# Row sums of slot attention: from a transpose and a DMA broadcast to a matmul with ones on all partitions

### Which function is being tuned?

```python
for _ in range(NUM_ITERS):                                   # 3
    sn = rmsnorm(slots, slot_norm_w)
    q_proj = sn @ Wq.T
    scores = jnp.einsum('bkd,bmd->bkm', q_proj, k_proj) * SCALE
    attn = jax.nn.softmax(scores, axis=-2)                   # over the slots
    attn = attn / (jnp.sum(attn, axis=-1, keepdims=True) + EPS)   # row sums over the context
    updates = jnp.einsum('bkm,bmd->bkd', attn, v_proj)
    slots = gru_cell(updates, slots, ...)
```

### What does the change do?

The row sums are formed on all partitions at once. ScalarE and VectorE split `racc` into a high and a low part, chunk by chunk; TensorE multiplies a 128x128 matrix of ones (stationary) with both; ScalarE copies the result back into `racc`, adding epsilon; VectorE takes the reciprocal of 128x512 in place, four times per iteration. The narrow matmuls, the transpose and the DMAs go.

```diff
-        def row_sums(it):
-            pe.wait_ge(racc_done, it * MT + MT)
-            pe.wait_ge(drained, it * 2 * MT + 2 * MT)
-            for i in range(NT):
-                c, k = i // TPC, i % TPC
-                ins = nc.tensor.matmul(quad0[:, 2, i:i + 1], racc[:, c % 2, c // 2, k * P:(k + 1) * P],
-                                       ones[:, 0:1], start=True, stop=True)
-            ins.then_inc(rs_pe, 1)
-
-        def turn_rinv(it):
-            pe.wait_ge(rinv_known, it + 1)
-            nc.tensor.transpose(quad0[0:NT, 3, 0:P], rinv_col[:], g.ident[:]).then_inc(rturn_pe, 1)
+        def row_sums(c, it):
+
+            pe.wait_ge(rsum_lo, it * NC + c + 1)
+            if c == 0:
+                pe.wait_ge(drained, it * 2 * MT + 2 * MT)
+            if c >= 2:
+                pe.wait_ge(rsum_taken, it * NC + c - 1)
+            bank = quad0[:, 2 + c % 2, :]
+            nc.tensor.matmul(bank, ones_r[:], racc_hi[c][:], start=True, stop=False)
+            nc.tensor.matmul(bank, ones_r[:], racc_lo[:, c % 2, c // 2, :], start=False, stop=True).then_inc(rs_pe, 1)
...
             for t in range(AHEAD, MT):
                 pair(t, 2, it)
-                if t == 5:
-                    row_sums(it)
-                if t == 7:
-                    turn_rinv(it)
-            pe.wait_ge(rinv_turned, it + 1)
+                if t in (9, 11):
+                    row_sums(t - 9, it)
+                    row_sums(t - 8, it)
+            pe.wait_ge(rsum_taken, it * NC + NC)
...
-        def rinv_copy(it):
-            act.wait_ge(rturn_pe, it + 1)
-            if it:
-                act.wait_ge(rinv_stored, it * 16)
-            nc.scalar.activation(rinv_rows[:], quad0[0:NT, 3, 0:P], ACT.Copy).then_inc(rinv_turned, 1)
+        def high_sums(c, it):
+            act.wait_ge(racc_done, it * MT + MT)
+            act.wait_ge(pair_pe, it * PAIRS + pair_no(LAST, 1) + 1)
+            nc.scalar.activation(racc_hi[c][:], racc[:, c % 2, c // 2, :], ACT.Copy).then_inc(rsum_hi, 1)
+
+        def take_sums(c, it):
+            act.wait_ge(rs_pe, it * NC + c + 1)
+            nc.scalar.activation(racc[:, c % 2, c // 2, :], quad0[:, 2 + c % 2, :], ACT.Copy, bias=EPS_ATTN
+                                 ).then_inc(rsum_taken, 1)
...
             for t in range(AHEAD, MT):
                 high_part(t, 2, it)
-                if t == 8:
-                    rinv_copy(it)
+                if t in (6, 7):
+                    high_sums(2 * t - 12, it)
+                    high_sums(2 * t - 11, it)
+                if t in (11, 12):
+                    take_sums(2 * t - 22, it)
+                    take_sums(2 * t - 21, it)
...
-        def rinv(it):
-            dve.wait_ge(rs_pe, it + 1)
-            nc.vector.tensor_scalar(rsum[:], quad0[:, 2, 0:NT], EPS_ATTN, None, ALU.add)
-            dve.drain()
-            nc.vector.reciprocal(rinv_col[:], rsum[:]).then_inc(rinv_known, 1)
+        def low_sums(c, it):
+            dve.wait_ge(rsum_hi, it * NC + c + 1)
+            at = racc[:, c % 2, c // 2, :]
+            nc.vector.tensor_tensor(racc_lo[:, c % 2, c // 2, :], at, racc_hi[c][:].bitcast(F32), ALU.subtract
+                                    ).then_inc(rsum_lo, 1)
+
+        def rinv(c, it):
+            dve.wait_ge(rsum_taken, it * NC + c + 1)
+            nc.vector.reciprocal(racc[:, c % 2, c // 2, :], racc[:, c % 2, c // 2, :])
+            dve.drain()
 
         def u_sums(c, it):
-            dve.wait_ge(rinv_here[c], 16 * (it + 1))
             dve.wait_ge(pair_pe, it * PAIRS + pair_no(LAST, c) + 1)
...
                 low_part(t, 2, it)
-                if t == 6:
-                    rinv(it)
+                if 7 <= t < 7 + NC:
+                    low_sums(t - 7, it)
...
             for t in range(MT):
                 low_part(t, 3, it)
+                if t in (0, 2, 5, 9):
+                    rinv((0, 2, 5, 9).index(t), it)
                 if t in (0, 3, 7):
                     u_sums((0, 3, 7).index(t), it)
...
-            sp.wait_ge(rinv_turned, it + 1)
-            for c in range(NC):
-                if it:
-                    sp.wait_ge(rinv_here[c], 16 * it)
-            sp.dma_start(rinv_dram.rearrange("(t p) -> t p", p=P), rinv_rows[:]).then_inc(rinv_stored, 16)
-            sp.wait_ge(rinv_stored, 16 * (it + 1))
-            for c in range(NC):
-                sp.dma_start(racc[:, c % 2, c // 2, :], rinv_dram[chunk(c)].partition_broadcast(P)
-                             ).then_inc(rinv_here[c], 16)
```

More of the change, by code:

```diff
@@ L530, in attention @@
     u_lo = [place(f"u_lo{c}", [P, DH, CW], F32R, u_at[c] + DH * CW * 4) for c in range(NC)]
-    rinv_rows = g.tiny("rinv_rows", [NT, P])
-    rinv_dram = nc.dram_tensor("rinv", (S,), F32).ap()
-    rinv_here = g.semaphores(*(f"rinv_here{c}" for c in range(NC)))
+    racc_hi = [place(f"racc_hi{c}", [P, CW], F32R, spot(c // 2, c % 2)) for c in range(NC)]
+    racc_lo = place("racc_lo", [P, 2, 2, CW], F32R, g.racc_at)
+    ones_r = g.tiny("ones_r", [P, P], F32R)
     t_r = place("t_r", [P, 2, CW], F32, spot(1, 6))
@@ L543, in attention @@
     n_diag = place("n_diag", [P, TPC, P], F32, g.ring_at + RING * CW * 4 + DH * CW * 4)
-    rsum = g.c_ssq
-    rinv_col = g.c_rstd
-    (
-        score_pe, drained, nmax, exped, rz_done, scaled, hi_done, lo_done, pair_pe, racc_done, rs_pe, rinv_known,
-        rturn_pe, rinv_turned, rinv_stored, u_done, u_hi_done, u_lo_done, hn_pe, r_pe, z_pe, xn_pe, tr_done, tz_done,
+    (
+        score_pe, drained, nmax, exped, rz_done, scaled, hi_done, lo_done, pair_pe, racc_done, rs_pe, rsum_hi,
+        rsum_lo, rsum_taken, ones_done, u_done, u_hi_done, u_lo_done, hn_pe, r_pe, z_pe, xn_pe, tr_done, tz_done,
         n_in_done, n_done, half_done, hn_read, h_done, h_hi_done, h_lo_done, sq_done, ss_pe, ss_read, ndiag_done,
@@ L553, in attention @@
         "score_pe", "drained", "nmax", "exped", "rz_done", "scaled_e", "hi_done", "lo_done", "pair_pe", "racc_done",
-        "rs_pe", "rinv_known", "rturn_pe", "rinv_turned", "rinv_stored", "u_done", "u_hi_done", "u_lo_done", "hn_pe",
+        "rs_pe", "rsum_hi", "rsum_lo", "rsum_taken", "ones_done", "u_done", "u_hi_done", "u_lo_done", "hn_pe",
         "r_pe", "z_pe", "xn_pe", "tr_done", "tz_done", "n_in_done", "n_done", "half_done", "hn_read", "h_done",
@@ L707, in gates @@
             product(2, 1, g.wih_hi, g.wih_lo, m_u, False, True).then_inc(z_pe, 1)
+        pe.wait_ge(ones_done, 1)
         for it in range(ITERS):
@@ L783, in rstd_copy @@
                                  ).then_inc(rstd_done, 1)
+        nc.scalar.activation(ones_r[:], ones[:], ACT.Copy).then_inc(ones_done, 1)
         for it in range(ITERS):
```

### Where does the old version spend its time?

One profiled execution on the slowest core, in us unless ns is written; L12 is line 12 of the kernel. 1 busy time (PEld: TensorE's weight loads), 2 busy tenths in 40 slices (PEclk: granted clock), 3 DMA queues, 4 the chain that ended last, 5 costly groups with the idle time before them and its releaser, 6 DMA issues.

```text
span 1300.8 us, 20171 instructions
## 1 busy us (share of the span) xinstructions
PE 1219.6 (94%) x7359; PEld 1070.6 (82%) x7359; DVE 900.7 (69%) x1696; ACT 681.6 (52%) x1089; POOL 194.5 (15%) x210
## 2 busy tenths in 40 slices
PE   3789999999999999999999999998999999999992
PEld 3668878887887888788778799998999999999992
DVE  6637765666877566687775774656777877877874
ACT  4537653334766333476643233335676776766750
POOL 3200002520000152000026400072000000000045
PEclk9889999999999999999999999999999999999996
DMA  9100000000000000000103000027677777777854
GB/s 310 32 1 1 1 1 33 1 1 1 1 1 1 33 1 1 1 1 1 66 33 97 1 1 9 2 99 226 198 222 223 231 228 226 233 218 225 248 156 148
DMA packets 57153, 114.14 MB, mean 88 GB/s; under 512 B 5997, under 2 KB 34526, under 8 KB 57054
## 3 DMA queue, kind: packets, MB, share of 16 engines
q1 hardware_dynamic: 52846, 104.44, 25.9%
q0 software_dynamic: 3072, 8.39, 2.1%
q10 hardware_dynamic: 1136, 0.02, 0.0%
HBM read 96.29 MB, written 16.54 MB: 87 GB/s over the span
## 4 chain that ended last, share of the span: by engine, by line
PE 76%; DVE 6%; POOL 4%; ACT 4%; issue 3%; DMA 1%; DVEq 0%; POOLq 0%; SPq 0%; ACTq 0%
PE quad L105 24%; PE quad L106 24%; PE quad L107 24%; POOL expert_in L1865 2%; DVE ring_lo L868 2%; POOL y_high L1858 1%; PE quad L643 1%; DVE racc L878 1%; ACT E L751 1%; PE quad L659 1%; ACT E L757 1%; ACT ring_hi L746 1%; PE quad L1406 1%; DVE E L848 1%; PE quad L651 1%
## 5 line engine op out<-in xcount | busy, mean ns | idle before, releaser
L1551 ACT ACTIVATE act_g<-quad 128x256 f32<-128x256 f32 x216 | 82.5, 382 | 146.8 <-PE quad L107 144.6
L105 PE MATMUL quad<-h_hi,a_hi 128*128 128x256 f32 x480 | 138.9, 289 | 7.6 <-DVE a_lo L1075 3.1
L106 PE MATMUL quad<-h_hi,a_lo 128*128 128x256 f32 x480 | 136.4, 284 | 0.0
L1613 DVE TENSOR_TENSOR hid<-act_g,quad 128x256 f32<-128x256 f32 x216 | 90.3, 418 | 66.5 <-PE quad L107 62.9
L107 PE MATMUL quad<-h_lo,a_hi 128*128 128x256 f32 x480 | 136.1, 284 | 0.0
L868 DVE TENSOR_TENSOR ring_lo<-E,ring_hi 128x512 fp32r<-128x512 f32 (+1 forms) x156 | 107.0, 725 | 33.1 <-ACT ring_hi L746 33.0
L105 PE MATMUL quad<-ring_hi,v_hi 128*128 128x512 f32 (+1 forms) x312 | 125.4, 402 | 4.2 <-DVE ring_lo L868 4.0
L751 ACT ACTIVATE E<-E,neg_max 128x2048 f32<-128x2048 f32 (+1 forms) x39 | 78.4, 2009 | 94.2 <-DVE neg_max L857 94.2
L105 PE MATMUL quad<-h_hi,k_hi 128*128 128x512 f32 (+1 forms) x312 | 124.9, 400 | 1.8 <-PEq L308 0.9
L106 PE MATMUL quad<-ring_hi,v_lo 128*128 128x512 f32 (+1 forms) x312 | 124.0, 398 | 0.0
L107 PE MATMUL quad<-ring_lo,v_hi 128*128 128x512 f32 (+1 forms) x312 | 123.6, 396 | 0.0
(11 more groups left out here) (278 smaller groups left out, 3327.3 us busy)
## 6 DMA issues: line engine op xcount, KB each, us to landing
w_raw<-in_w SPq DMA_DIRECT2D x138, 512.0 KB, 4.5
expert_in<-zeros SPq DMA_DIRECT2D x2, 2432.0 KB, 19.1
ex_rows<-expert_in SPq DMA_DIRECT2D x17, 256.0 KB, 4.5
expert_out<-y_rows SPq DMA_DIRECT2D x16, 256.0 KB, 3.4
racc<-rinv SPq DMA_DIRECT2D x12, 256.0 KB, 3.7
a_raw<-in_w SPq DMA_DIRECT2D x6, 512.0 KB, 4.9
x_rows<-in_x SPq DMA_DIRECT2D x4, 512.0 KB, 5.4
ctx_rows<-in_ctx SPq DMA_DIRECT2D x3, 512.0 KB, 10.7
```

The lines of the kernel that those rows point to most:

```text
L105: nc.tensor.matmul(dst, w_hi, m_hi, start=start, stop=False)
L106: nc.tensor.matmul(dst, w_lo, m_hi, start=False, stop=False)
L1551: nc.scalar.activation(act_g[:, k % HIDDEN], gates[:, k % 2, :], ACT.Silu).then_inc(act_done, 1)
L1613: nc.vector.tensor_tensor(hid[:, k % HIDDEN], act_g[:, k % HIDDEN], gates[:, 2 + k % 2, :], ALU.mult).then_inc(hid_done, 1)
```

### What were the times without the change?

| | |
|---|---|
| median of 3 runs | 1301.91 us (1297.88 to 1302.6) |
| profiled execution | 1302.61 us, span 1300.8 us |
| TensorE matmul busy | 1219.6 us, 94% |
| VectorE busy | 900.7 us, 69% |
| ScalarE busy | 681.6 us, 52% |
| chain that ended last | TensorE 76%, VectorE 6%, GpSimd 4%, ScalarE 4% |
| mean granted TensorE clock | 0.974 of full speed |

### What was predicted before the run?

TensorE was taken to bound the kernel where the change acts, with pairs then waiting behind VectorE's reciprocals. A net cost of 6.6 us per iteration, 20 us in three, plus about 2 us in the last gave 1324 us, range 1310 to 1342.

### What happened to the run time?

New time over old: 1.016, so slower.

| | before | after |
|---|---|---|
| median | 1301.02 us (4 runs, 1297.88 to 1302.6) | 1321.65 us (4 runs, 1318.74 to 1322.84) |
| profiled execution, span | 1302.61 us, 1300.8 us | 1321.72 us, 1320.0 us |
| TensorE matmul busy | 1219.6 us | 1218.3 us |
| VectorE busy | 900.7 us | 939.7 us |
| ScalarE busy | 681.6 us | 694.1 us |

The kernel became 1.6% slower: the ratio of after to before is 1.016, with a 95% interval of 1.0141 to 1.0179. TensorE has as much work as before, VectorE 39 us more.

What follows compares the result with a forecast made beforehand.

Steps and rivals of the forecast that it cites:

- Price of the wide reciprocal: VectorE's 128x512 reciprocal, four times per iteration: 5.9 ns per column from two narrow ones, estimated at 3.2 us each.
- Chunk 3: In attention's second half, pairs wait behind VectorE's reciprocals: it ends near 28 instead of 18 us, about 10 us later.
- End of chunk 2: TensorE work around the row sums: 6.2 us removed, 1.8 and 0.9 us added, 3.5 us gained per iteration without VectorE.
- The terms removed: TensorE, per iteration: narrow row-sum matmuls 3.47 us, slowed following matmuls 1.8, transpose 0.2, ring-tile stall 0.65; together 6.2 us.
- a stall for the next split tile: TensorE's wait for the next ring tile, as ScalarE had waited for the transpose: 0.65 us removed per iteration.
- what the shorter end of chunk 2 is worth without VectorE's delay: If 512 columns cost 0.73 us like the subtraction, TensorE bounds chunk 3, kernel about 1293 us; faster given 0.08.
- The last iteration: The shared expert's splits queue on VectorE too, adding about 2 us in the last iteration.
- Matmuls slowed by new gaps: TensorE matmuls slowed after the new gaps may add a little; no size given.
- the net of 6.6 us per iteration: Net cost per attention iteration, from chunk 3 about 10 us later and 3.5 us gained on TensorE; 20 us in three.

### Why was the prediction right, and where it missed?

The forecast was 1324 us, from 1310 to 1342, slower; measured were 1321.65 us against 1301.02. The main cause of the loss is the one it named: the four reciprocals of 128x512 per iteration, 3.35 us each, stand in VectorE's queue between the low parts that TensorE's pairs of chunk 3, the last 13 before the gates, wait for. With copies at their place, 0.42 us each, the kernel took 1296.78 us; with the reciprocals put alone into the kernel before, on the old route of the sums, 1325.99 us against 1301.23. Both ways they are worth 25 us.

- *Price of the wide reciprocal.* Two narrow ones, 164 ns for one column and 253 ns for sixteen, gave 5.9 ns per column and an estimate of 3.2 us. Measured were 3.35 us for 512 columns and 1.74 us for 256: from one column to 512, 6.2 ns per column. The step was sound, with a size 4% low. Dividing the time of an operation by its columns at two widths was enough to see that the wide form could not cost what a subtraction of the same shape costs, 0.69 us.
- *Chunk 3.* Walking through VectorE's order, pair by pair, gave 28 us from the first pair to the gates; it took 27.27 us, where it had taken 17.74. VectorE's sum of work alone does not give this: with half the columns inverted chunk 3 took 22.25 us although VectorE was busy in only 18.77 of them.
- *End of chunk 2.* The forecast was 3.5 us less: 6.2 removed, 2.7 added. The stretch fell by 3.13 us, from 19.83 to 16.70. The terms removed (3.47, 1.8, 0.2 and 0.65 us) add up to 6.1, and the last of them, a stall for the next split tile, was read too long: the matmuls on its two sides start at 201.97 and 202.59 us, 0.62 apart where 0.23 is usual, so 0.39 us were lost. With these two put right the same sum gives 3.2 us. The matmuls behind the narrow row sums no longer run at a lowered clock: the granted clock of that stretch went from 0.91 to 1.00.
- *The step that failed: what the shorter end of chunk 2 is worth without VectorE's delay.* The forecast counted the 3.5 us per iteration as a net gain if the reciprocals were cheap, so that the kernel would take 1293 us (1301.91 less three times 3.5 would be 1291.4). With copies at their place it took 1296.78 us: the three iterations gained 1.35, 1.27 and 2.01 us between the last addition of rows and the gates. Chunk 3 of the first still took 19.53 us there instead of 17.74. In the kernel before, the first low part of chunk 3 lay in the ring of four split tiles 2.49 us ahead of its pair, and TensorE met no wait there. With the new sums ScalarE makes chunk 3's first high part only after it has copied the last sums back, so the lead is 0.15 us (206.06 and 206.21 us in the kernel after), TensorE starts on the first tile as it is made, and any work on VectorE behind it shows. So 1.8 of the 3.1 us gained in chunk 2 are paid back there. With the reciprocals in both kernels it is 2.08 us: chunk 3 took 25.19 us with the old sums, which keep the lead, and 27.27 with the new. In the kernel with copies the trace tells two parts apart. The wait for the second pair (0.53 us of idle time, ended at 205.84 us) lies ahead of GpSimd's first subtraction at 206.36, and a copy and a multiplication stand on VectorE ahead of the low part it is for. Three later stops (pairs at 210.21, 214.54 and 216.27 us) stand right behind low parts that VectorE's meetings with GpSimd had delayed. What the kernel would take without copies was not run.
- *The last iteration.* About 2 us more were added, since the shared expert's splits queue on VectorE too. They did not come: that stretch grew by 6.13 us, less than the 6.40 us of each of the other two. The last iteration was longer in both kernels, by 1.8 us before (39.36 against 37.57) and by 1.5 after (45.49 against 43.97), so the splits were no new cost. With the reciprocals alone put into the kernel before, though, that iteration did grow by 9.27 us where the others grew by 7.4: there the splits, which delay the first low part of chunk 3, cut its lead over TensorE from 2.52 to 0.59 us, and the wait for the second pair rose from 1.44 to 3.07 us. The new sums have lost that lead in every iteration already (0.15 us in the first), so there the splits had little left to take.
- *Matmuls slowed by new gaps.* After the wait of 3.44 us the granted clock of the next 4.8 us was 0.64 and the matmuls were 0.43 us apart. The trace shows no cost: they ended at 215.9 us, where the next low part had just become ready at 215.85 us, and VectorE, which the pairs waited for, was busy 4.73 of those 4.80 us.

So the net of 6.6 us per iteration (10 less 3.5 is 6.5) measured 6.40 us, and the loss was put some 2 us too high by the last iteration. The gain in chunk 2 was near its size, but what it was worth to the whole, 10.5 us by the forecast in three iterations, came to 4.5. The net came out all the same because the forecast had put the whole 10 us of chunk 3 down to the reciprocals: replacing them by copies took off 7.74 us, and 1.8 us, the lost lead, stayed. The two errors of the split cancel in the sum.

The Trainium skill, page "VectorE: DVE Perf Modes", section "First, the fixed hardware budget", says that the reciprocal is an iterated division with a repeat count of 8. The trace agrees in that the reciprocal takes 3.35 us for 512 columns, where the subtraction of two tiles of that shape takes 0.69 us. An estimate from that page's clock of 0.96 GHz, with eight cycles per element, would be 8.3 ns per column or 4.3 us for 512; the measured 3.35 us decides.

### What carries over to other kernels?

An operation that moves from one column to a broadcast tile is done once per element: price it by its time at two widths, not by its count or by another operation of the same shape. Then walk the order of the engine that gets it: with a ring of four tiles and 1.4 us per pair, a block of 3.35 us left TensorE waiting, and so did one of 1.74 us in a stretch of 22.25 us where VectorE was busy for 18.77 us and TensorE for 19.06. A stage that ends sooner is worth only as much as the next one can use; look whether the next stage then starts with its buffers filled.

### What did the runs show of the hardware that had not been expected?

VectorE and GpSimd slowed each other when both subtracted. With the copies in place of the reciprocals, VectorE's subtraction took 1.62 us instead of 0.69 while GpSimd's two took 3.21 us; beside a reciprocal, in the kernel after, the same two took 2.52 us and the reciprocal its 3.35 us:

```profile
211.79 2.52 POOL L1037 TENSOR_TENSOR u_lo<-u_f,u_hi 128x512 fp32r<-128x512 f32 x2 [164.93 <-ACT u_hi L758]
```

The times fit taking turns. With the copies GpSimd's two begin at 206.36 us. If one of them takes half of 2.52 us, an estimate, the first ends near 207.6 us, VectorE's 0.69 us then end near 208.4 us (its row ends at 208.42), and only then does GpSimd's second run, to 209.57 us. The kernel before has such meetings too: in its chunk 3 three of VectorE's subtractions took 3.39 us, where three without GpSimd at work took 1.89, and GpSimd's two took 2.99 us. There TensorE met no wait. In the kernel after GpSimd's subtractions fall beside reciprocals, and VectorE's subtraction into the ring took 685 ns on average instead of 728. The Trainium skill, page "SBUF — State Buffer", section "SBUF: two separate sides", says that the two engines share a pair of ports, that a VectorE operation with two SBUF inputs and a GpSimd operation that reads SBUF contend for it, and that the one that starts first holds it for its whole instruction while the other waits. The trace agrees, with 1.62 against 0.69 us for a subtraction that began after GpSimd's; the reciprocal has one input, and in the kernel after it took 3.35 us with GpSimd at work (from 211.74 us) as without (from 205.98 us).
